# Turning one quarter of each squared symmetric matrix with PE in a GNN kernel on eight cores

## The edit

A power of a symmetric matrix is symmetric. Block 0 is computed whole as before (rows 0 to 127, all 256 columns), block 1 only in its right half (columns 128 to 255). The missing lower left quarter is the upper right quarter turned: PE transposes it from the copied block 0 in `Pw` back into the left half of bank 0, and ACT copies it from there to `Pw`. The transpose stands in the middle of the product between the squarings: after two of four output tiles, in the normalised squarings (5, 8, 11) after three of four. ACT makes three copies where it made two: block 0 (256 columns, it raises `s_upper`), the right half of block 1 (128 columns), the turned quarter (128 columns, it raises `s_sqe`).

```diff
-        TURN_AH, TURN_G = NORMALISED[0] + 1, NORMALISED[1] + 1
-        SQUARED = [[J * k + m + 1 + (k >= TURN_AH) + (k >= TURN_G) for m in range(J)] for k in range(SQUARINGS)]
+        TURN_AH, TURN_G = NORMALISED[0] + 2, NORMALISED[1] + 2
+        SQUARED = [[(J + 1) * k + m + 1 + (k >= TURN_AH) + (k >= TURN_G) for m in range(J + 1)]
+                   for k in range(SQUARINGS)]
...
-                for m in range(J):
-                    a.wait_ge(s_sq, SQUARED[k][m])
-                    scale = inv[:, NORMALISED.index(k) + 1, 1:2] if k in NORMALISED else 1.0
-                    e = a.activation(Pw[(k + 1) % 2][:, m, :], (Sb, Pb)[k % 2][m][:, 0:N], ACT.Copy, scale=scale)
-                e.then_inc(s_sqe, 1)
+                dst, bk = Pw[(k + 1) % 2], (Sb, Pb)[k % 2]
+                scale = inv[:, NORMALISED.index(k) + 1, 1:2] if k in NORMALISED else 1.0
+                a.wait_ge(s_sq, SQUARED[k][0])
+                a.activation(dst[:, 0, :], bk[0][:, 0:N], ACT.Copy, scale=scale).then_inc(s_upper, 1)
+                a.wait_ge(s_sq, SQUARED[k][1])
+                a.activation(dst[:, 1, P:N], bk[1][:, P:N], ACT.Copy, scale=scale)
+                a.wait_ge(s_sq, SQUARED[k][2])
+                a.activation(dst[:, 1, 0:P], bk[0][:, 0:P], ACT.Copy).then_inc(s_sqe, 1)
...
                 for i in range(2):
                     for j in range(J):
+                        if between and i == 1 and j == late:
+                            between()
...
+                bk = (Sb, Pb)[k % 2]
                 for m in range(J):
-                    bk = (Sb, Pb)[k % 2][m]
                     for c in range(J):
-                        mm = pt.matmul(bk[:, 0:N], src[:, c, m * P:(m + 1) * P], src[:, c, :],
+                        mm = pt.matmul(bk[m][:, m * P:N], src[:, c, m * P:(m + 1) * P], src[:, c, m * P:N],
                                        start=(c == 0), stop=(c == J - 1))
                     mm.then_inc(s_sq, 1)
...
-                multiply(*pre_turn(k))
+
+                def lower():
+
+                    pt.wait_ge(s_upper, k + 1)
+                    pt.transpose(bk[0][:, 0:P], Pw[(k + 1) % 2][:, 0, P:N], ident[:]).then_inc(s_sq, 1)
+                multiply(*pre_turn(k), between=lower, late=k in NORMALISED)
```

More of the change, by code:

```diff
@@ L327, in build @@
         s_sq, s_sqe, s_part, s_tot = sem("s_sq"), sem("s_sqe"), sem("s_part"), sem("s_tot")
+        s_upper = sem("s_upper")
         s_deg, s_turned, s_read = sem("s_deg"), sem("s_turned"), sem("s_read")
@@ L779, in folded_weights, with times_wc @@
                 mm.then_inc(pre["fold"], 1)
-            def times_wc(k):
+            def times_wc(k, between=None, late=False):
                 for i, a in enumerate(XT_GROUPS[:-1]):
@@ L791, in times_wc, with times_adj @@
                 mm.then_inc(pre["y"], 1)
-            def times_adj(k):
+            def times_adj(k, between=None, late=False):
                 pt.wait_ge(pre["yt"], k + 1)
@@ L804, in times_adj, with multiply @@
                 mm.then_inc(pre["u"], 1)
-            def multiply(y, u):
+            def multiply(y, u, **turn):
                 if y is not None:
-                    times_wc(y)
+                    times_wc(y, **turn)
                 if u is not None:
-                    times_adj(u)
+                    times_adj(u, **turn)
             def total(r, out_, rhs):
```

## What the kernel has to compute

```python
def _L0_gnn_ref(x, L, adjacency, Wc, bc, g1, be1, ...):
    eig = jnp.linalg.eigvalsh(L)
    lam_max = eig[-1] + 1e-08
    L_norm = 2.0 * L / lam_max - jnp.eye(N, dtype=L.dtype)
    xp = jnp.einsum('mn,bnf->bmf', L_norm, x)
    h = xp @ Wc + bc
    h = _layernorm(h, g1, be1)
    h = jax.nn.relu(h)
    x1 = h + x
    ...
# L = adj, the 256 x 256 matrix; x is 32 x 256 x 128, float32
```

## The kernel as it stood

| what | value |
|---|---|
| time, median of 3 (lowest to highest) | 632.17 us (631.39 to 632.99) |
| span of the profiled execution, slowest core | 629.8 us |
| PE busy over the span | 566.6 us (90%) |
| ACT busy | 435.4 us (69%) |
| DVE busy | 414.9 us (66%) |
| mean granted TensorE clock of that core | 0.964 |
| first squaring starts, last squaring starts | 9.95 us, 57.36 us |
| first squaring, 8 matmul instructions | 3.78 us |
| the others, 8 matmul instructions | 1.89 us (one 1.99 us) |

### Its profile

One profiled execution on the slowest core, in us unless ns is written; L12 is line 12 of the kernel. 1 busy time (PEld: TensorE's weight loads), 2 busy tenths in 40 slices (PEclk: granted clock), 3 DMA queues, 4 the chain that ended last, 5 costly groups with the idle time before them and its releaser, 6 DMA issues.

```text
span 629.8 us, 14023 instructions; the slowest of 8 cores (625.6 to 629.8 us)
## 1 busy us (share of the span) xinstructions
PE 566.6 (90%) x4438; PEld 450.9 (72%) x4438; DVE 414.9 (66%) x1694; ACT 435.4 (69%) x1195; POOL 230.6 (37%) x451
## 2 busy tenths in 40 slices
PE   4999799889999999999999999999864985989993
PEld 3899788767877777877878778777653433876883
DVE  5521534788889889889888888877853345743435
ACT  1443376979989889989989989989732933537552
POOL 1321433274464465355355446335442004020001
PEclk9999899999999999999999999999987896989987
DMA  8930000011011011011011011000000000000001
GB/s 252 322 101 0 2 2 2 3 35 35 2 36 35 2 35 34 3 35 36 2 35 35 2 35 36 2 2 2 2 1 1 0 1 1 1 0 1 1 2 33
DMA packets 14008, 18.28 MB, mean 29 GB/s; under 512 B 880, under 2 KB 10864, under 8 KB 13296
## 3 DMA queue, kind: packets, MB, share of 16 engines
q1 hardware_dynamic: 13936, 17.40, 9.1%
HBM read 16.87 MB, written 0.52 MB: 28 GB/s over the span
## 4 chain that ended last, share of the span: by engine, by line
PE 59%; DVE 8%; ACT 3%; issue 3%; POOL 2%; POOLq 0%; DVEq 0%; ACTq 0%
PE bank L907 7%; PE bank L1078 6%; PE bank L862 6%; PE bank L997 5%; PE bank L898 4%; PE bank L981 4%; PE bank L957 4%; PE bank L968 4%; PE bank L927 3%; PE bank L854 3%; PE bank L849 2%; PE bank L939 2%; PE bank L922 2%; PE bank L884 2%; PE bank L885 2%
## 5 line engine op out<-in xcount | busy, mean ns | idle before, releaser
L638 ACT ACTIVATE Ex<-bank,nmax 128x256 f32<-128x256 f32 x256 | 119.0, 478 | 43.2 <-DVE nmax L1279 43.2
L1279 DVE CUSTOM_DVE_ANT_0 bank<-bank,MaskBias 128x256 f32<-128x256 f32 x256 | 100.8, 450 | 21.2 <-PE bank L898 21.1
L494 POOL TENSOR_TENSOR ve<-mv,eps 128x2 f32<-128x2 f32 x104 | 22.6, 217 | 164.8 <-DVE mv L1233 163.6
L495 POOL TENSOR_TENSOR rs<-ve,nhalf 128x2 f32<-128x2 f32 x104 | 72.8, 700 | 8.1
L907 PE MATMUL bank<-ident,Ex 128*128 128x128 f32 x512 | 72.6, 275 | 1.6 <-ACT Ex L638 1.3
L651 ACT ACTIVATE PTs<-bank 128x512 f32<-128x512 f32 x128 | 66.6, 628 | 0.7 <-POOL Hall L482 0.7
L907 PEld LDWEIGHTS bank<-ident,Ex 128*128 128x128 f32 x512 | 58.5, 141 | 6.6 <-ACT Ex L638 5.2
L638 ACT ACTIVATION_READ_ACCUMULATOR Ex<-bank,nmax 128x1 f32 x256 | 53.6, 209 | 0.0
L1230 DVE BATCH_NORM_STATS2 bn<-bank 128x6 f32<-128x128 f32 x128 | 31.6, 288 | 18.8 <-PE bank L939 9.3
L482 POOL TENSOR_TENSOR Hall<-rows,Yt 128x512 f32<-128x512 f32 x16 | 20.8, 1302 | 58.6 <-ACT Yt L588 58.6
L862 PE MATMUL bank<-AhT,Xn 128*128 128x256 f32 x128 | 37.9, 420 | 4.2 <-POOL Xn L543 4.1
(11 more groups left out here) (239 smaller groups left out, 1395.1 us busy)
## 6 DMA issues: line engine op xcount, KB each, us to landing
Tring<-in_xT SPq DMA_DIRECT2D x16, 256.0 KB, 3.0
Xring<-in_x SPq DMA_DIRECT2D x16, 256.0 KB, 3.4
Hall<-in_xT SPq DMA_DIRECT2D x1, 2048.0 KB, 19.1
weights<-in_weights SPq DMA_DIRECT2D x1, 1152.0 KB, 10.6
Hall<-in_xT SPq DMA_DIRECT2D x1, 1024.0 KB, 12.9
Wih<-in_L_gnn_WihT SPq DMA_DIRECT2D x1, 1024.0 KB, 20.8
Whh<-in_L_gnn_WhhT SPq DMA_DIRECT2D x1, 1024.0 KB, 23.0
Hall<-in_xT SPq DMA_DIRECT2D x1, 768.0 KB, 8.2
```

The source lines that it names most:

```text
L495: return g.tensor_tensor(out_, tmp, nhalf[:, 0:n_], ALU.pow)
L638: e = a.activation(Ex[h][:, j, :], Hd[h][:, j * N:(j + 1) * N], ACT.Exp, scale=-1.0, bias=nmax[:, h, j:j + 1], accum_out=rsum[par][:, h, j ...
L1279: e = d.tensor_tensor_reduce(o, o, MaskBias[:, j, :], -1.0, LARGEST, ALU.add, ALU.min, nmax[:, h, j:j + 1])
```

## Measured

Faster: a run takes 0.77% less time than it did.

The changed kernel took 626.53 us (626.17 to 628.22) beside 632.58 us for the kernel before; the ratio is 0.9923, with a 95% interval of 0.9902 to 0.9944, so 4.9 us of 632.17 (3.5 to 6.2). The medians given for the kernel before take in its executions in a slower state (here one of 644.51 us among four; the median of the other three is 632.17 us), while every ratio is formed from fast executions alone. Timed again beside fresh runs of the kernel before, the change gave 0.9937 (0.9913 to 0.9961), 4.0 us. It is faster.

A forecast was written before the change was run, and what follows sets the result against it. PE was taken to bound the kernel between the first squaring and the last; the squarings' gains summed to 3.8 us, all passed on to what follows, giving 628.4 us, range 626.8 to 630.6.

The forecast's parts named there:

- Main cause: In each squaring PE no longer issues half of block 1, a quarter of 1.73 us, saving 0.43 us.
- The transpose: One transpose added on PE per squaring, estimated at 0.11 to 0.15 us.
- the longer hand-over: PE to ACT to PE to ACT to PE: room behind times_adj, gain 0.3 us; tight behind times_wc, gain 0.13.
- the seven with room behind times_adj: Seven squarings followed by times_adj, where the hand-over fits: 0.3 us gained each, 2.2 us in all.
- counted as tight: Squarings followed by times_wc, with the turned quarter ready just after PE is through: 0.13 us gained each, 0.7 for five.
- The copy of 128 columns: ACT's copy of the turned quarter, estimated at 0.28 us from 0.39 for 256 columns and 0.60 for 512.
- The first normalised squaring: First of the normalised squarings, claimed to gain 0.4 us.
- The last normalised squaring: Last of the normalised squarings, where PE already waited 0.33 us for ACT: gain about nothing.
- The way to a slower kernel: Hand-overs half a microsecond longer, eight times_wc steps losing 0.4 us each, clock lowered: about 634.5 us; chance of slower 0.04.
- The first squaring: The opening squaring, with PE at half speed, claimed to gain about 0.5 us.
- The sum: Gains of all squarings together, from the first squaring to the last: 3.8 us.
- what follows moves up by as much: Work starting from the last total over PE was to move up by the whole 3.8 us.

## Afterwards

### Why the prediction was right, and where its terms were off

- Main cause, forecast and shown: in the stage of the 15 squarings, each with a product behind it, PE bounds the kernel, and half of block 1, a quarter of each squaring, is no longer issued. I put that at 0.43 us a squaring. A squaring went from 1.73 to 1.31 us; computing the left half again, with all else of the change kept, cost 5.8 us from the second squaring to the last total over PE (50.42 against 44.58 us on cores with no other delay, here called undisturbed) and left the kernel 2.1 us slower than before (ratio 1.0034, 1.0018 to 1.0050).
- The transpose, put at 0.11 to 0.15 us of PE: it holds PE for 0.11, start to start. Its row's duration of 0.27 us reaches to its end and overlaps the next instructions. The Trainium skill, page "TensorE: Matmul & The Clock Gate", section "Part 4: PE-mode transpose", gives about 275 ns for a 128 x 128 one within a kernel (in bf16). The row agrees, but the step to the next instruction decides what a busy PE pays.
- The product behind a squaring hides the longer hand-over (PE, ACT, transpose on PE, ACT again) where it is the long times_adj, and hardly where it is the short times_wc. I put the gain at 0.3 us a step for the first and 0.13 for the second, 0.43 for a pair. A pair went from 6.13 to 5.71 us, 0.42. The reason was right too: with the transposes left out the squaring behind times_wc no longer waits, and a pair takes 5.30 us.
- Two steps of this account missed, and cancelled by luck. Squaring 8 was counted among the seven with room behind times_adj. As a normalised one it has its transpose only after three of four output tiles, and the next squaring waited: the transpose and its wait cost about 0.29 us there instead of 0.11. Squaring 9, counted as tight, had room, since the change also puts the four transposes of the matrix G behind it: it paid 0.11. Squarings 7 to 9 together went from 9.42 to 8.86 us, 0.56, as forecast.
- The copy of 128 columns, estimated at 0.28 us: it takes 0.28. The Trainium skill, page "ScalarE: Activation LUTs", section "What ACT_TABLE_LOAD costs", gives 186 ns and 0.833 ns an element for such an instruction, and 93 ns more where the scale is read from memory. The estimate from it for 128, 256 and 512 columns is 0.29, 0.40 and 0.61 us, and 0.49 for 256 with the scale read from memory; the rows have 0.28, 0.38 and 0.60, and 0.47 for the scaled copy of 256, so the trace agrees within 0.02 us.
- The first normalised squaring, 0.4 us: with the one behind it, 0.7 were forecast and 0.74 measured (7.73 to 6.99 us), but the cause was not named. Before, PE waited 0.72 us there for the matrix Ah, which four transposes turn. The change turns it one squaring later, and that move alone, in the kernel before, is worth 0.35 us from second squaring to last total (47.42 against 47.77 us). So about a tenth of the gain has nothing to do with the symmetry. The last normalised squaring, put at nothing, gave 0.1 (3.33 to 3.24 us).
- The way to a slower kernel that I had priced, hand-overs half a microsecond longer and a clock lowered by PE's pauses, did not come about: on the slowest core PE stood still 0.7 of the 42.8 us from the second squaring on (1.1 of 46.0 before), and the granted clock was 1.00 there on all eight cores.
- The first squaring, 0.5 us: the mean over cores fell by 0.5 (4.76 to 4.25 us), but it lasts 4.1 to 5.3 us before and 3.9 to 5.0 after, as PE comes to full speed sooner on one core than on another, and in the second profile of the change the mean was 4.66. This term is not settled.
- The sum, 3.8 us: the mean core gained 3.6 us in this stage in one profiled execution and 3.1 in another. Behind the first squaring's step undisturbed cores gained 3.2 us (3.3 predicted). That what follows moves up by as much held in the first profile: behind the last total the mean core needs 565.4 us before and 565.6 after.
- The time, 628.4 us with a range from 626.8: the measured median, 626.53 us, is 1.9 us below it and just below the range; by the ratios of the two timings the time is 627.3 and 628.2 us, inside it. What was mis-sized in the first timing is the step from a stage's gain to the slowest core's time (4.9 us, 3.5 to 6.2, against the forecast 3.8). The profiles put no cause behind that difference: behind the squarings the cores of one execution differ by 3 to 5 us, those with the lower granted clock needing longer (in the profile before 566.2 to 567.2 us at 0.964 and 563.5 to 564.5 at 0.969), and that spread is larger than what is to be explained. In the second timing the mean of the cores' spans fell by 3.0 us (628.3 to 625.3), so a gain beyond the squarings is not shown.
- What the sum left out is a new limit. The masks that DVE prepares wait for the load of the weights, and the trace for the first scaling comes behind them. Before, no core waited for it in the profile; after, two of eight did, and their step took 3.73 and 3.92 us instead of 3.24 (in the second profile none did); with the transposes left out two did again. On one core DVE could start on the masks only at 20.99 us, on another of the same execution at 16.12. With the transpose behind times_wc placed still earlier, after the first output tile, the stage got 0.7 us shorter on undisturbed cores, but in the profiled execution one core waited 1.57 us there and was the slowest; the time was no different from the change's (627.26 us, ratio 0.9929).

Taken one after the other on undisturbed cores, from the second squaring to the last total: 47.77 us before; 47.42 with the turns moved; 50.42 with the transposes and the split copies as well, block 1 still whole; 44.58 without its left half. So the moved turns give 0.35 us, the hand-over costs 3.0, and the columns left out give 5.8. Leaving only the transposes out of the changed kernel prices the hand-over a second way, at 2.9 us.

### What to carry to other kernels

Where an engine runs without idle, price an instruction by the step from its start to the next start, not by the duration of its row, and price a hand-over by where each link lands in the work between: within the long product the transpose cost 0.11 us, within the short one 0.3, for a wait of a tenth and a weight load that no longer hid. If a diff moves something else along with its main idea, try that line alone; here it made 0.35 of 3.2 us. And when a stage gets shorter, look at which load or engine now ends last on the unluckiest core, for that core sets the time.

### What the runs showed of the hardware

- The row of granted clock does not show PE's slow start. On core 0 of the kernel before the eight matmuls of the first squaring took 3.78 us, twice the later 1.89, while the granted clock of that stretch (9.95 to 13.50 us) reads 1.00. Durations have to be compared.
- After the same pause of PE the clock fell on some cores and not on others. Every core waits 2.13 us for the first layer's z behind the squarings; in the profile of the kernel before five cores then ran the next products slower and three did not. On core 0 the table by stretches (columns: stretch, length, busy us and count of PE, PEld, DVE, ACT and POOL, granted clock, DMA share, GB/s) then shows:

```profile
68.00:70.00 2.00, 2.00 (x16) 2.00 (x16) 1.70 (x6) 0.56 (x1) 1.38 (x2) 0.77 0.00 0
70.00:72.00 2.00, 2.00 (x11) 2.00 (x11) 1.55 (x3) 0.00 (x0) 1.86 (x2) 0.50 0.00 0
```

and on core 7 of the same execution

```profile
68.00:70.00 2.00, 2.00 (x21) 2.00 (x20) 1.65 (x6) 0.39 (x1) 1.24 (x3) 1.00 0.00 0
70.00:72.00 2.00, 1.33 (x9) 0.88 (x7) 1.69 (x6) 0.63 (x2) 1.61 (x2) 1.00 0.00 0
```

  Core 0 ran the next times_adj in 3.54 us, core 7 in 1.95, and behind the last total they needed 567.2 and 564.2 us; 0.50 is the lower of TensorE's two levels, 1.2 GHz, and 1.00 the upper. The Trainium skill, page "TensorE: Matmul & The Clock Gate", section "What's actually happening", says that the window in which activity is judged runs freely and isn't reset when a kernel starts. That would fit equal pauses with unequal outcomes; no run here tests it.
